# The first group's range sums and scales in free columns of held PSUM banks, and half of the first norm on VectorE

## What was changed

- The transposed sums of the first group go into columns 384 to 511 of the bank that holds the shared expert's first transposed weight (341 columns of it are in use), and the spread maxima into the same columns of the bank of the second. Neither takes a bank of its own, and both wait until the native weights have been copied out of that bank. Two new semaphores tell of them. Groups 1 to 3 are as before.
- In the first norm ScalarE scales tiles 0 and 1 and VectorE tiles 2 and 3.
- The third weight of the shared expert is turned later, after the first group's sums are gathered, and the schedule hands out banks accordingly.
- The orders of all four engines are replaced, from the first letters to the last.

In the diff the order strings are cut to their first line; the rest is new too.

```diff
@@ -98,7 +98,7 @@
 NATIVE = 2
 
 
-PREPARE = {-3: "t0 u0", -2: "c0 m0 m1", -1: "v0", 1: "u1 g0 t1 m2", 2: "s0 p0 q0 t3 p1 q1 m3 v1 g1", 3: "r0",
+PREPARE = {-3: "t0 u0", -2: "c0 m0 m1", 1: "u1 t1 g0 m2 v0", 2: "s0 p0 q0 t3 p1 q1 m3 v1 g1", 3: "r0",
            4: "t2 s1 u2 v2 p2 q2 v3", 5: "r1 r2 u3 m5", 6: "q3 p3", 7: "m4", 8: "g2 r3", 9: "s2",
            10: "t4 p4 u4 v4 q4 m6 t5", 11: "m7 r4", 12: "v6 m8 p5 u5 q5", 13: "v5 g3", 14: "s3 r5 u7",
            15: "u6 t6 q6 p6", 16: "q7", 17: "t7 p7", 18: "v7 r6", 19: "u8 q8", 20: "t8 p8", 21: "r7 v8 r8"}
@@ -212,10 +212,10 @@
     def gather(self, g):
 
         assert all(n in self.measured for n in GROUPS[g])
-        self.add("gather_max", g=g, added=dict(self.added), use=self.bank())
+        self.add("gather_max", g=g, added=dict(self.added), use=self.bank() if g else self.turned[0][0])
 
     def spread(self, g):
-        self.add("spread_max", g=g, use=self.bank())
+        self.add("spread_max", g=g, use=self.bank() if g else self.turned[0][1])
         self.add("scale_units", g=g)
         if g == 0:
             while self.unscaled:
@@ -691,41 +691,42 @@
 
 ORDER = {
     "gpsimd": (
-        "nLLLLLLLsLLfEEssssssssssEsssnsEssssWWWssfssssWWWsssnssWWsssYsssbspbppbnbpspppbsbspysbpppubbpspssbppp"
...
+        "nLLLLLssLssfLLELsssssEssssnsssEEsssWsssWsWWssssfWnsssWWWsssssbsspbpbsppbYnpppsbbspsybpppbubpsspsbppp"
...
     ),
     "tensor": (
-        "BTTzTTNgGNSTTTGhhSTThTTdThhdhdhGddShTTTTddhhddTTdhGdhShddTTTTdddhRhTdTXhdzhTdTdhhdTddghhhdhddhhhdhdd"
...
+        "TBTzTTGNSgNThhGTTSTTTThdThdhhdhGddShTTTdTddhhTdTddGhhShdTTddTTddhhRTThXdhddzTThhdddgTdhhhhdddhhhhddd"
...
     ),
     "scalar": (
-        "lBCzNNMMMPPPPMrsPhhsssPPhPPsPhhPPMMhhsMhPPPsssAAPhhPsssAhhAAhAAssPPPAAPhhsPlhPsQshzPssPPhhZWPsWWhhsh"
...
+        "lCBzMMMNPPPPNMhPrhPsPPhssPsPhPPshMMhhsMhPPPsAsAshhPPAsshAhshAAAsAPPPPsAhhssPPlhhsszPPshZWsPQWhPhhsWs"
...
     ),
     "vector": (
-        "nMMzgGrSUPPPOOPPjGhhSUPPhPPMMMhPPPhchGhSUhPPPcMMMMhhPPcGhShhUnPPPchRPPhXhPhczPhPhPccPghhhrjQhhchhhcn"
...
+        "nlMMzGSgPPPPUOOrGhSPhUPPhPjPPhPMMMhPcGhhSUhPPPcMMMMPhPcGhhhShUnPPPchPRhPPXhhczPPhcQhPPhchgrhjhhhhccn"
...
     ),
 }
 
@@ -885,6 +886,8 @@
         rstd_made = signal("rstd_made")
         w_top_made = signal("w_top_made")
         var_made = signal("var_made")
+        more_xn_made = signal("more_xn_made")
+        first_gathered, first_spread = signal("first_gathered"), signal("first_spread")
         eps_made = signal("eps_made")
         xn_made = signal("xn_made")
         shift_made = signal("shift_made")
@@ -946,6 +949,7 @@
             ahead_by = ps[:, pairs:pairs + NT * E * E].rearrange("p (t i j) -> p t i j", t=NT, i=E)
             return by_expert(NT * E), ahead_by, by_expert(pairs + NT * E * E)
 
+        beside = lambda g: 0 if g else 3 * P
         kind_of = lambda c: w_scale[:, c // 2:c // 2 + 1]
 
         def raw_free(q, s):
@@ -1052,6 +1056,7 @@
                     q.wait_ge(var_made, s["i"] + 1)
                     q.wait_ge(consts_made, consts)
                     q.wait_ge(xn_made, s["i"])
+                    q.wait_ge(more_xn_made, min(s["i"], 1))
                     pool.tensor_scalar(neg_mean[:, :], moments[:, :, 0], -1.0, None, ALU.mult)
                     pool.tensor_scalar(var_eps[:, :], moments[:, :, 1], LN_EPS, X_SCALE ** -2, ALU.add, ALU.mult
                                        ).then_inc(eps_made)
@@ -1169,17 +1174,23 @@
                     for by, count in s["added"].items():
                         if count:
                             q.wait_ge(measured[by], count)
-                    bank_free(use)
-                    pe.transpose(psum[use.bank][0:5 * len(GROUPS[g]), 0:P], greatest[g][:, :], ident[:, :]
-                                 ).then_inc(filled[use.bank])
+                    if g:
+                        bank_free(use)
+                    else:
+                        q.wait_ge(drained[use.bank], use.n + 1)
+                    pe.transpose(psum[use.bank][0:5 * len(GROUPS[g]), beside(g):beside(g) + P], greatest[g][:, :], ident[:, :]
+                                 ).then_inc(filled[use.bank] if g else first_gathered)
                 elif kind == "spread_max":
                     g, use = s["g"], s["use"]
                     kinds = 5 * len(GROUPS[g])
                     q.wait_ge(greatest_made, g + 1)
                     q.wait_ge(more_made, more)
-                    bank_free(use)
-                    pe.matmul(psum[use.bank][:, 0:kinds], ones[0:kinds, :], spread[g][:, :], start=True, stop=True
-                              ).then_inc(filled[use.bank])
+                    if g:
+                        bank_free(use)
+                    else:
+                        q.wait_ge(drained[use.bank], use.n + 1)
+                    pe.matmul(psum[use.bank][:, beside(g):beside(g) + kinds], ones[0:kinds, :], spread[g][:, :], start=True,
+                              stop=True).then_inc(filled[use.bank] if g else first_spread)
                 elif kind == "turn_weights":
                     n, k, use = s["n"], s["k"], s["use"]
                     i = n % RAWS
@@ -1208,6 +1219,7 @@
                 elif kind == "norm_turn":
                     use = s["s"].use
                     q.wait_ge(xn_made, s["i"] + 1)
+                    q.wait_ge(more_xn_made, 1)
                     bank_free(use)
                     for t in range(NT):
                         turn = pe.transpose(psum[use.bank][:, t * P:(t + 1) * P], xn[:, t, :], ident[:, :])
@@ -1404,7 +1416,7 @@
                         q.wait_ge(x_low, left.n)
                     elif isinstance(left, Use):
                         q.wait_ge(filled[left.bank], left.f + 1)
-                    for t in range(NT):
+                    for t in range(NT if s["i"] else NT // 2):
                         done = act.activation(xn[:, t, :], xs[:, b * NT + t, :], ACT.Identity, bias=xn_shift[:, t:t + 1],
                                               scale=rstd[:, t:t + 1])
                     done.then_inc(xn_made)
@@ -1558,20 +1570,36 @@
                 if kind == "gather_max":
                     g, use = s["g"], s["use"]
                     kinds = 5 * len(GROUPS[g])
-                    q.wait_ge(filled[use.bank], use.f + 1)
-                    v.tensor_reduce(greatest_of[g][:, :], psum[use.bank][0:kinds, 0:P], AX.X, ALU.max
-                                    ).then_inc(drained[use.bank])
-                    q.wait_ge(drained[use.bank], use.n + use.d)
+                    if g:
+                        q.wait_ge(filled[use.bank], use.f + 1)
+                    else:
+                        q.wait_ge(first_gathered, 1)
+                    made = v.tensor_reduce(greatest_of[g][:, :], psum[use.bank][0:kinds, beside(g):beside(g) + P], AX.X,
+                                           ALU.max)
+                    if g:
+                        made.then_inc(drained[use.bank])
+                        q.wait_ge(drained[use.bank], use.n + use.d)
+                    else:
+                        chained(made)
+                        chain()
                     v.tensor_scalar(spread[g][:, :], ident[0:kinds, 0:kinds], greatest_of[g][:, 0:1], 1 / HALF_SCALE,
                                     ALU.mult, ALU.mult).then_inc(greatest_made)
                 elif kind == "spread_max":
                     g, use = s["g"], s["use"]
                     pw, e = power[g], len(GROUPS[g])
                     first = GROUPS[g][0]
-                    q.wait_ge(filled[use.bank], use.f + 1)
-                    v.tensor_scalar(pw[:, :], psum[use.bank][:, 0:5 * e], 2.0 ** -53, 2.0 ** 47, ALU.max, ALU.min
-                                    ).then_inc(drained[use.bank])
-                    q.wait_ge(drained[use.bank], use.n + use.d)
+                    if g:
+                        q.wait_ge(filled[use.bank], use.f + 1)
+                    else:
+                        q.wait_ge(first_spread, 1)
+                    made = v.tensor_scalar(pw[:, :], psum[use.bank][:, beside(g):beside(g) + 5 * e], 2.0 ** -53, 2.0 ** 47,
+                                           ALU.max, ALU.min)
+                    if g:
+                        made.then_inc(drained[use.bank])
+                        q.wait_ge(drained[use.bank], use.n + use.d)
+                    else:
+                        chained(made)
+                        chain()
                     chained(v.tensor_scalar(pw[:, :].bitcast(U32), pw[:, :].bitcast(U32), 0x7F800000, None,
                                             ALU.bitwise_and))
                     chain()
@@ -1637,6 +1665,12 @@
                     for t in range(NT):
                         done = v.bn_aggr(moments[:, t, :], stats[:, t, :])
                     done.then_inc(var_made)
+                elif kind == "norm_scale" and s["i"] == 0:
+                    q.wait_ge(rstd_made, 1)
+                    for t in range(NT // 2, NT):
```

(42 more changed lines are left out.)

## The computation

```python
B, L, D = 4, 512, 128           # E = 8 experts, top 4, 341 hidden units; 16 heads of 64

def ffn(x):                     # x is a normed input
    gate = einsum('bsd,ed->bse', x, Wg) + routing_bias
    _, top_idx = top_k(gate, 4)
    weights = softmax(gate where chosen, else -inf)
    out = swiglu(x, Ws1, Ws2, Ws3)                        # the shared expert
    h1 = einsum('bsd,ehd->ebsh', x, W1)
    h2 = einsum('bsd,ehd->ebsh', x, W2)
    eo = einsum('ebsh,edh->ebsd', sigmoid(h1) * h1 * h2, W3)
    return out + einsum('ebsd,bse->bsd', eo, weights)

x = x + 0.5 * ffn(layernorm(x))
x = x + attention(layernorm(x))          # causal softmax attention, W_qkv and W_out
x = x + 0.5 * ffn(layernorm(x))
```

## Baseline

| | us |
|---|---|
| median of 3 runs | 652.08 |
| lowest, highest | 651.74, 652.24 |
| profiled execution, its own time | 652.0 |
| its span | 650.3 |
| TensorE (PE) busy | 633.4 (97%) |
| VectorE (DVE) busy | 591.8 (91%) |
| ScalarE (ACT) busy | 565.4 (87%) |
| GpSimd (POOL) busy | 498.4 (77%) |

### Its profile

How to read it: one execution, slowest core, us unless ns; L and a number is a source line. 1 busy time by engine, 2 the same in 40 slices (tenths; PEclk the granted TensorE clock), 3 DMA queues, 4 the chain that set the end, 5 groups by cost and what they waited for, 6 DMA issues and landing times.

```text
span 650.3 us, 20977 instructions
## 1 busy us (share of the span) xinstructions
PE 633.4 (97%) x7846; PEld 416.7 (64%) x7846; DVE 591.8 (91%) x1653; ACT 565.4 (87%) x1110; POOL 498.4 (77%) x617
## 2 busy tenths in 40 slices
PE   5799999999999999999999999999999999999997
PEld 3477665656676566667657566756666667666566
DVE  4798889999999999999999999999999998888777
ACT  4999997999999999999989999998999996574654
POOL 4245695789999688899958899997799997664545
PEclk9899999999999999999999999999999999999999
DMA  7900000477889368779857898772789886100000
GB/s 204 276 8 1 2 2 2 82 135 119 143 120 159 66 110 130 129 138 134 130 73 101 125 157 137 123 152 42 127 132 151 135 140 98 35 18 2 17 2 18
DMA packets 226489, 62.97 MB, mean 97 GB/s; under 512 B 213202, under 2 KB 225620, under 8 KB 226388
## 3 DMA queue, kind: packets, MB, share of 16 engines
q1 hardware_dynamic: 226388, 61.64, 55.3%
HBM read 7.87 MB, written 1.05 MB: 14 GB/s over the span
## 4 chain that ended last, share of the span: by engine, by line
PE 92%; ACT 2%; DVE 2%; DMA 2%; issue 1%; SPq 0%; POOL 0%; DVEq 0%
PE bank L1156 27%; PE bank L1158 25%; PE bank L1157 25%; PE bank L1326 9%; PE bank L1289 5%; DMA pT<-paired 2%; PE bank L1191 1%; DVE probs L1802 1%; PE bank L1238 0%; PE bank L1194 0%; DVE glu L1715 0%; ACT qh L1397 0%; PE bank L1213 0%; DVE glu L1710 0%; DVE xs L1741 0%
## 5 line engine op out<-in xcount | busy, mean ns | idle before, releaser
L1119 POOL TENSOR_TENSOR glul<-glu,gluh 128x512 f16<-128x512 f32 x191 | 219.0, 1162 | 82.0 <-ACT gluh L1493 81.4
L1123 POOL TENSOR_TENSOR paired<-probs,paired 128x512 f16<-128x512 f32 x160 | 184.4, 1163 | 21.6 <-ACT paired L1518 20.0
L1472 ACT ACTIVATE glu<-bank,tanh_scale 128x512 f32<-128x512 f32 x167 | 112.3, 680 | 37.3 <-PE bank L1158 36.1
L1510 ACT ACTIVATE probs<-probs,exp_bias 128x128 f32<-128x128 f32 (+3 forms) x256 | 129.2, 552 | 2.6 <-POOL exp_bias L1131 2.6
L1802 DVE CUSTOM_DVE_ANT_0 probs<-bank,causal,score_scale 128x128 f32<-128x128 f32 (+3 forms) x256 | 126.3, 546 | 3.4 <-PE bank L1326 2.0
L1493 ACT ACTIVATE gluh<-glu 128x512 f16<-128x512 f32 x191 | 113.9, 621 | 16.6 <-DVE glu L1715 16.3
L1710 DVE SCALAR_TENSOR_TENSOR glu<-glu,bank 128x512 f32<-128x512 f32 x167 | 113.6, 680 | 13.8 <-ACT glu L1472 13.4
L1156 PE MATMUL bank<-w3h,gluh 128*128 128x128 f16 x708 | 124.7, 219 | 0.1
L1158 PE MATMUL bank<-w3h,glul 128*128 128x128 f16 x708 | 124.6, 219 | 0.0
L1157 PE MATMUL bank<-w3l,gluh 128*128 128x128 f16 x708 | 124.6, 219 | 0.0
L1715 DVE SCALAR_TENSOR_TENSOR glu<-glu,bank 128x512 f32<-128x512 f32 x167 | 114.8, 687 | 5.8
(11 more groups left out here) (244 smaller groups left out, 1605.0 us busy)
## 6 DMA issues: line engine op xcount, KB each, us to landing
pT<-paired SPq DMA_TRANSPOSE x160, 3.3
attention_raw<-in_L_attn_W_qkv SPq DMA_DIRECT2D x6, 256.0 KB, 5.5
xs<-in_L_attn_inputs SPq DMA_DIRECT2D x4, 256.0 KB, 4.3
vh<-in_L_ffn_W SPq DMA_DIRECT2D x6, 128.0 KB
pT<-in_L_ffn_W SPq DMA_DIRECT2D x6, 128.0 KB
out<-xs SPq DMA_DIRECT2D x3, 256.0 KB, 2.5
raw_more<-in_L_ffn_W SPq DMA_DIRECT2D x4, 128.0 KB
attention_raw<-in_L_attn_W_out SPq DMA_DIRECT2D x2, 256.0 KB, 6.5
```

The costliest lines, as they stand in the source:

```text
L1119: pool.tensor_tensor(glul[pair][:, :], g[:, :], gluh[pair][:, :], ALU.subtract).then_inc(glu_low)
L1123: pool.tensor_tensor(paired[n % PAIRED][:, 1, :], probs[n % PROBS][:, :], paired[n % PAIRED][:, 0, :], ALU.subtract).then_inc(probs_low)
L1472: act.activation(g[:, :], psum[b1.bank][:, :], ACT.Tanh, scale=tanh_scale[:, j:j + 1]).then_inc(tanh_made)
L1510: e = act.activation(pr[:, at:at + (qt + 1) * P], pr[:, at:at + (qt + 1) * P], ACT.Exp, bias=exp_bias[:, gp % 2, qt, head:head + 1], scale ...
```

## A guess before measuring

It took TensorE as nearly full from 30 us and ScalarE as the limit before that. Gains of 2.4 + 0.5 + 0.3, about 3.2 us, were kept at 2.7 for later loads, giving 649.4 us, range 647.4 to 651.7.

## Measured

New time over old: 0.9986, so close to no change.

| | before | after |
|---|---|---|
| median, us (20 runs each) | 651.81 | 651.23 |
| lowest to highest, us | 651.36 to 653.63 | 650.90 to 651.60 |
| span of the profiled execution, us | 650.3 | 649.3 |
| TensorE busy, us | 633.4 | 632.7 |
| VectorE busy, us | 591.8 | 596.6 |

The ratio of after to before is 0.9986, with a 95% interval from 0.9979 to 0.9992: the change gives 0.9 us by the ratio and 0.58 us by the medians. That is within 0.2% of no change.

A forecast was written before the change was run, and what follows sets the result against it.

The forecast's parts named there:

- The early scales: At the start, first sums turned at about 11 us instead of 13.66, half scales near 13.5 instead of 17.14.
- ScalarE's gap filled, weights split 2.4 us sooner: ScalarE sums expert 2 inside its 2.56 us gap, splits weights about 2.4 us sooner; TensorE's 3.44 us wait shrinks alike.
- The late exponential as a gain of 0.5 us: Router's exponential and table loads behind the first real activation feed TensorE perhaps 0.5 us sooner, still paid before first down product.
- The split norm, 0.3 us: Splitting ScalarE's 1.65 us norm gives at most about 0.3 us, as TensorE turns the shared expert's weights then.
- The lead is kept because TensorE is full from 30 us on: TensorE, nearly full from 30 us (437.90 of 440.00 us busy from 100 to 540), keeps its work; only starting idle goes.
- The way to the other side: Redrawn orders: second 2.1 us stall, two more idle us at first down product; about 653.5 us; all slower cases 0.09.

The follow-up runs named there:

- the first experiments: Runs beside the kernel before at 652.08 us: new orders to 30 us 651.10, new orders behind 60 us 651.87, multiplies reading PSUM 649.65, first router's exponential left out 649.05.

## Looking back

### Why the forecast had the start right and the gain too large

The main cause: the new start put TensorE about 2 us ahead by 25 us, and VectorE took it back between 25 and 60 us. Some small VectorE operations with all operands in SBUF now fall on GpSimd's subtractions of 1.16 us and are held until those end: a multiply of 10 x 10 numbers took 1.18 us where it took 0.22 before. With two such multiplies reading one operand from PSUM and one scale table made on GpSimd, in the same order of steps, the multiply took 0.21 us, TensorE's idle time from 25 to 60 us fell from 2.33 to 1.24 us, and the kernel took 649.65 us (ratio to the kernel before 0.9964, 0.9951 to 0.9976), where the changed kernel has 0.9986 (0.9979 to 0.9992). So 1.09 of the 2.05 us that were lost there are shown to come from these operations. The rest lies for the most part before 30 us and stays open (below).

The measured 651.23 us lies inside the forecast's range, which went up to 651.7, but owes that to the width of the range. The gain is 0.6 to 0.9 us where 2.7 were forecast, and what is left of it comes in part from stretches for which the forecast had no term. Step by step:

- **The early scales: right, and 0.6 us later than forecast.** The forecast turned the first sums at 11 us and had scales near 13.5. They were turned at 11.04 us, and the reciprocal that makes the scales began at 14.14 us instead of 17.14. The spread had to wait behind the first native product.
- **ScalarE's gap filled, weights split 2.4 us sooner: right.** The first split began at 15.46 us instead of 17.73, 2.3 us sooner. TensorE's longest wait there was 1.13 us instead of 3.44, and the first down product came at 27.47 us instead of 29.72.
- **The late exponential as a gain of 0.5 us: not borne out.** It let the first hidden activation go at 19.53 us instead of 25.28, but the next one stood behind two table loads of 1.28 us and began at 23.53. The first high half of a hidden tile came at 24.54 us instead of 22.88. With the exponential left out altogether, in a kernel whose multiplies were no longer held, the time fell by 0.4 us by the medians and 0.8 us by the ratios, with intervals that overlap.
- **The split norm, 0.3 us: wrong.** ScalarE's part fell from 1.65 to 0.88 us, but TensorE turned the norm at 8.66 us instead of 8.63. It was busy until then with the shared expert's two transposes of 0.83 us, and the new order puts the gate weights between them. With the new code under the old orders the kernel took 652.12 us against 652.36, no difference.
- **The lead is kept because TensorE is full from 30 us on: the step that failed.** A full TensorE in the kernel before says that the others were just ahead of it there, and not how far. VectorE had been busy for 32.68 of 35.00 us from 25 to 60 us; the changed kernel asks for the same work sooner, and its held operations make it 34.26 of 35.00. TensorE's idle time rose there by 2.05 us. When the two multiplies and the last scale table were out of the subtractions' way, its idle time from 30 to 60 us was 0.10 us instead of 1.33, so VectorE did have room for most of the lead. The lead that was forecast at 3.2 us and kept at 2.7 was 2.06 us at 25 us (1.33 us less idle time and 0.73 us less busy time), and it was about 0 at 60 us, where both kernels have 584.7 us of TensorE's busy time left.
- **The way to the other side: its size was right, its chance too low.** The forecast named new stalls from the redrawn orders of the size of 2 us, and gave all slower cases 0.09. Stalls of 2.05 us came, between 25 and 60 us instead of in the middle. They didn't make the kernel slower because TensorE idles 0.88 us less from 120 to 200 us, where a wait of 1.24 us on a transposing DMA at 143.34 us is gone, and because TensorE's busy time over the whole span is 0.73 us less. Neither was forecast; that they made up for the stalls is luck.
- **The granted clock: left out.** The profile before shows 0.67 from 20 to 25 us, that is time at the lower of the two levels, behind TensorE's wait of 3.44 us; product matmuls there follow each other by 0.43 us instead of 0.21. In the changed kernel the longest wait there is 1.13 us and the clock is 1.00. With the new code under the old orders the wait was 3.50 us and the clock fell again. The forecast had the number among its rows and no term for it. What it was worth is not settled. It may be the 0.73 us of busy time; but with the new start and the old orders behind 30 us TensorE was busy for 633.4 us at a clock of 1.00, as much as in the kernel before, and with the new code under the old orders for 632.8 us with the clock fallen.

The Trainium skill says of this in "SBUF — State Buffer", section "Who interferes with whom", that a VectorE instruction with two SBUF inputs contends with a GpSimd instruction that reads SBUF, that tensor_scalar can hold the shared pair of ports in its two-port modes, and that whoever issues first has the pair for the whole instruction. The trace agrees in the main: tensor_scalar was held to 1.18 us and an update with two SBUF inputs to about 1.1 us, while the form with one input from PSUM took 0.21 us beside the same subtraction. In the kernel before, a tensor_scalar that began 0.02 us behind the start of a subtraction was not held (0.13 us); which of the two had issued first the trace doesn't show.

What stays open: 0.94 us of TensorE's waits at 27.47 us stand behind the held update of silu_scale (the two updates took 1.32 us instead of 0.48). No run took that hold away, so its share is read from the trace alone. It stayed (0.94 to 0.96 us) in every kernel with the new start, also with the router's exponential left out, so the table loads are not its cause. Nor is it settled where the net gain lies: with the old start and only the orders behind 60 us new, the kernel took 651.87 us against 652.08 (ratio 0.9995, 0.9986 to 1.0003), and with the new start and the old orders behind 30 us, 651.10 against 652.08 (0.9982, 0.9973 to 0.9991).

### What to carry to other kernels

A lead at the start is worth something only if every engine behind it can run as far ahead: for the next stretch, read the second busiest engine's slack, not only how full the limiting one is. Where VectorE and GpSimd both work, give the tiny VectorE operations on a chain an operand from PSUM, or move them to another engine; the order that keeps them clear of GpSimd's long ones is lost as soon as anything moves in time. And a run that removes one suspect should be read for whether it moved the other.

### What the runs showed of the hardware

- What was held to the end of GpSimd's subtraction and what was not, in one kernel: tensor_scalar on 10x10 and 128x24 elements (1.18 and 0.99 us instead of 0.22 and 0.13) and scalar_tensor_tensor with two SBUF inputs on 128x3 (1.07 instead of 0.22 for the one that met the subtraction) were held; a reciprocal on 128x8 with one SBUF input took 0.20 us inside a subtraction of 1.16, and so it is not every operation on SBUF. The multiply that was not held had one operand from PSUM and was a scalar_tensor_tensor instead of a tensor_scalar. No run parts the two; but scalar_tensor_tensor with two SBUF inputs was held in the same trace, so the form alone doesn't free it.
- Executions differed along with their granted clock. Of 21 executions of the kernel before that ran beside the first experiments, 12 had a mean granted clock of 0.997 and a median of 651.8 us, and 9 had 0.995 and a median of 652.9 us. All 20 executions of the changed kernel had 0.999 or 1.000 and lay between 650.90 and 651.60 us. The clock went with the start: all 26 executions of the other kernels with the new start had 0.999 or 1.000, and all 23 of the other kernels with the old start 0.994 to 0.997. It is not all of the spread, since one of those at 0.997 took 653.65 us. Between the slowest and the fastest execution lay 2.3 us before and 0.7 us after, a larger difference than that of the medians.
